# Attention and expert layer: first values projected in two halves later, clears of later stacks moved, third batch's last sum moved

### Which function is being tuned?

```
q, k, v = x @ Wq, x @ Wk, x @ Wv         # 16 heads of 8; q and k rotated by position
attn    = softmax(causal(q k^T / sqrt(8))) v @ Wo
x       = layernorm(x + attn)
g       = softmax(x @ Wr)                # 8 experts, the best two taken, weights made to sum to 1
x       = layernorm(x + sum over the two of w_e * (relu(x @ W1[e]) @ W2[e]))
```

### What was edited?

Three things. On the first batch, the projection of the values (PE) and its copies (ACT) stood behind the third M item as one step of two halves; now each half is a step of its own, one behind the tenth step of the list of maxima (the item numbered 8, as the list also holds one "MT" step) and one two steps later. POOL waits for the first `max_split` before it clears the stacks of units 2 and 3. At the end, the last Z steps of batch 2 (squares summed, scale, power, final product) all go behind tile step 79, where POOL has issued its last scatter, and the store of batch 2 goes behind the loads of both halves of batch 3.

```diff
-    steps += first[:3] + [("VF", 1, 0, 0)] + laid(*range(NG)) + first[3:M_HALF + LEAD] + stack(1, 0)
+    steps += first[:10] + [("VF", 1, 0, 0)] + first[10:12] + [("VF", 1, 0, 1)] + laid(*range(NG)) + first[12:M_HALF + LEAD]
+    steps += stack(1, 0)
...
-            73: z(1, 9, 10), 74: z(2, 4), 76: z(2, 5), 78: z(2, 6, 7, 8), 79: z(2, 9, 10)}
+            73: z(1, 9, 10), 74: z(2, 4), 76: z(2, 5), 79: z(2, 6, 7, 8, 9)}
...
-    halves = [("Z", half, 3, 0) for half in range(2)] + [("Z", half, 3, m) for half in range(2) for m in range(1, 6)]
+    halves = [("Z", half, 3, 0) for half in range(2)] + [("Z", 0, 2, 10)]
+    halves += [("Z", half, 3, m) for half in range(2) for m in range(1, 6)]
...
-            def values_first():
+            def values_first(half):
 
                 pe.wait_ge(w_in, 32)
-                for half in range(2):
-                    for t in range(4):
-                        mm = nc.tensor.matmul(opsum[half][...], xT[...], wv[:, :], ...)
-                    mm.then_inc(v_there, 1)
+                for t in range(4):
+                    mm = nc.tensor.matmul(opsum[half][...], xT[...], wv[:, :], ...)
+                mm.then_inc(v_there, 1)
...
                     if kind == "VF":
-                        for half in range(2):
-                            act.wait_ge(v_there, half + 1)
-                            nc.scalar.activation(vraw[:, 4 * half:4 * half + 4, :]..., opsum[half][:, :],
-                                                 ACT.Copy).then_inc(osb_done, 1)
+                        act.wait_ge(v_there, m + 1)
+                        nc.scalar.activation(vraw[:, 4 * m:4 * m + 4, :]..., opsum[m][:, :],
+                                             ACT.Copy).then_inc(osb_done, 1)
...
                         lay_v(g)
                         if steps is before and g == 1:
+                            pool.wait_ge(max_split, 1)
                             for later in (2, 3):
                                 clear_queries(later)
                                 stack_keys(nc.gpsimd, later)
```

More of the change, by code:

```diff
@@ L885, in project_first @@
                                      ).then_inc(proj_first, 1)
-            def values_first():
+            def values_first(half):
                 pe.wait_ge(w_in, 32)
-                for half in range(2):
-                    for t in range(4):
-                        mm = nc.tensor.matmul(opsum[half][:, P * t:P * t + P], xT[:, 512 * half + P * t:512 * half + P * t + P],
-                                              wv[:, :], start=True, stop=True, skip_group_check=True)
-                    mm.then_inc(v_there, 1)
+                for t in range(4):
+                    mm = nc.tensor.matmul(opsum[half][:, P * t:P * t + P], xT[:, 512 * half + P * t:512 * half + P * t + P],
+                                          wv[:, :], start=True, stop=True, skip_group_check=True)
+                mm.then_inc(v_there, 1)
             def pv_group(b, steps, db, g, n, part):
@@ L1113, in section @@
                     if kind == "VF":
-                        values_first()
+                        values_first(m)
                     if kind not in IN_SLOT:
@@ L1164, in section @@
                     if kind == "VF":
-                        for half in range(2):
-                            act.wait_ge(v_there, half + 1)
-                            nc.scalar.activation(vraw[:, 4 * half:4 * half + 4, :].rearrange("p a c -> p (a c)"), opsum[half][:, :],
-                                                 ACT.Copy).then_inc(osb_done, 1)
+                        act.wait_ge(v_there, m + 1)
+                        nc.scalar.activation(vraw[:, 4 * m:4 * m + 4, :].rearrange("p a c -> p (a c)"), opsum[m][:, :],
+                                             ACT.Copy).then_inc(osb_done, 1)
                     if kind == "PH" and b + db < B and m not in (2, 3, 4, 5):
```

### What does the profiler show before the change?

How to read it: one execution, slowest core, us unless ns; L and a number is a source line. 1 busy time by engine, 2 the same in 40 slices (tenths; PEclk the granted TensorE clock), 3 DMA queues, 4 the chain that set the end, 5 groups by cost and what they waited for, 6 DMA issues and landing times.

```text
span 790.9 us, 19174 instructions
## 1 busy us (share of the span) xinstructions
PE 702.5 (89%) x7212; PEld 433.3 (55%) x7212; DVE 550.8 (70%) x933; ACT 434.4 (55%) x546; POOL 273.2 (35%) x345
## 2 busy tenths in 40 slices
PE   6589998999989899999988999999988989999970
PEld 3444544445453444455434545454445989999970
DVE  7787787777878877876887786868860536422763
ACT  1025654666555466655544665646677556666640
POOL 4700011100522263034133700805400635777671
PEclk9668998999999999998999999989999999999995
DMA  4222452220200143020003322000402212234723
GB/s 124 50 55 48 118 155 56 56 56 16 42 2 2 30 94 84 14 56 3 2 2 67 101 52 47 12 2 22 142 10 59 76 56 69 91 89 112 209 87 109
DMA packets 45738, 49.01 MB, mean 62 GB/s; under 512 B 7025, under 2 KB 35697, under 8 KB 45649
## 3 DMA queue, kind: packets, MB, share of 16 engines
q1 hardware_dynamic: 39932, 36.30, 19.4%
q0 software_dynamic: 4544, 9.38, 3.4%
q10 hardware_dynamic: 1172, 2.11, 0.9%
HBM read 16.99 MB, written 13.47 MB: 39 GB/s over the span
## 4 chain that ended last, share of the span: by engine, by line
PE 62%; DVE 20%; POOL 7%; ACT 6%; issue 3%; DMA 2%; ACTq 0%; POOLq 0%; SPq 0%; DVEq 0%
PE opsum L915 14%; DVE negm L1296 11%; PE slot L999 10%; PE slot L1077 8%; PE slot L972 8%; ACT probs L1195 5%; PE opsum L1092 4%; PE slot L1092 4%; POOL wide_rope L584 3%; PE slot L1016 2%; PE slot L983 2%; PE slot L1010 1%; PE opsum L939 1%; DVE mparts L1401 1%; DMA yk<-y_rows 1%
## 5 line engine op out<-in xcount | busy, mean ns | idle before, releaser
L1195 ACT ACTIVATE probs<-slot 128x1024 f32<-128x1024 f32 (+1 forms) x320 | 297.9, 939 | 240.4 <-PE slot L1010 125.7
L1296 DVE TENSOR_REDUCE negm<-slot 128x2 f32<-128x1024 f32 (+2 forms) x320 | 354.0, 1116 | 82.1 <-PE slot L983 61.3
L915 PE MATMUL opsum<-probs,vaug 128*32 128x256 f32 (+3 forms) x2304 | 183.3, 402 | 2.3 <-ACT probs L1195 2.2
L1609 POOL DMA_INDIRECT y_rows<-xT,xins x78 | 80.8, 1036 | 96.5 <-DVE xT L1359 86.7
L972 PE MATMUL slot<-early,stq 62*128 62x512 f32 (+3 forms) x384 | 76.7, 428 | 10.1 <-DMA stq<-parts 4.5
L999 PE MATMUL slot<-stq,early 64*128 64x512 f32 (+3 forms) x384 | 79.2, 436 | 5.9 <-DVE negm L1296 3.7
L1077 PE MATMUL slot<-xinT,parts 128*128 128x128 f32 x624 | 83.3, 276 | 0.9 <-DVE xinT L1347 0.7
L972 PE MATMUL slot<-stk,stq 62*128 62x512 f32 (+3 forms) x384 | 75.5, 420 | 9.4 <-DVE negm L1296 8.6
L999 PE MATMUL slot<-stq,stk 64*128 64x512 f32 (+3 forms) x384 | 77.4, 429 | 4.9 <-DVE negm L1296 3.9
L915 PEld LDWEIGHTS opsum<-probs,vaug 128*32 128x32 f32 x2304 | 49.1, 109 | 57.2 <-issue 42.2
L1077 PEld LDWEIGHTS slot<-xinT,parts 128*128 128x128 f32 x624 | 75.9, 192 | 2.4 <-DVE xinT L1347 2.0
(11 more groups left out here) (197 smaller groups left out, 806.3 us busy)
## 6 DMA issues: line engine op xcount, KB each, us to landing
stq<-parts SPq DMA_DIRECT2D x116, 64.0 KB
xins<-x_rows SPq DMA_DIRECT2D x78, 65.0 KB, 1.8
stk<-parts SPq DMA_DIRECT2D x64, 64.0 KB
early<-parts SPq DMA_DIRECT2D x52, 64.0 KB
yk<-y_rows SPq DMA_DIRECT2D x6, 512.0 KB, 5.4
w1s<-in_L_ffn_W_dram SPq DMA_DIRECT2D x1, 2048.0 KB, 9.7
stq<-mrow SPq DMA_DIRECT2D x126, 4.0 KB
x_rows<-blank SPq DMA_DIRECT2D x30, 65.0 KB, 2.5
```

Source lines behind the costliest of these rows:

```text
L915: mm = nc.tensor.matmul(opsum[half][32 * h:32 * h + 32, 512 - w + first:512 - w + last], vaug[g][:, j, h, :], probs[k % RING][:, bank, col ...
L1195: nc.scalar.activation(probs[m % RING][:, :, 0:wide], slot[s][:, :, 0:wide], ACT.Exp, scale=SCALE).then_inc(left[s], 1)
L1296: nc.vector.tensor_reduce(dst, src, AX.X, ALU.max, negate=True).then_inc(left[s], 1)
L1609: nc.gpsimd.indirect_dma_start(y_rows, bass.IndirectOffsetOnAxis(ap=xin[k % XB][:, D:D + 1].bitcast(U32), axis=0), y[k % YB], None).then_i ...
```

### What were the times without the change?

| | before |
|---|---|
| median of 3 runs | 790.44 us (789.36 to 794.47) |
| the profiled execution, time | 792.62 us |
| its span in the trace | 790.9 us |
| PE, DVE, ACT, POOL busy | 89%, 70%, 55%, 35% |
| granted clock of PE over the span | 0.948 |

### What happened to the run time?

The kernel now needs 0.63% less time.

The changed kernel takes 785.63 us (median of 22 executions, 778.42 to 788.98); the kernel before took 792.21 us over as many (783.17 to 799.47). The ratio is 0.9937, 95% interval 0.9913 to 0.9961: about 5 us faster (3.1 to 6.9). The ratio is taken over fast executions alone, those within 1.5% of the fastest of their kernel, and the medians over all, so it is not their quotient (the medians lie 6.6 us apart). The forecast, 781.8 from 790.4, was a ratio of 0.989. A second comparison, with another six executions of the changed kernel, gave 0.9894 (0.9837 to 0.9952), so about 8 us.

What follows compares the result with a forecast made beforehand. The prediction took PE to bound the units behind the start; 790.4 less 6.3 us at the start and 1.9 us at the end gave 782.2, and a little for an earlier clock rise made it 781.8 us, range 778.5 to 786.5.

Steps and rivals of the forecast that it cites:

- The held split: At the start, POOL's memsets hold DVE's first split for 6.66 us; clears that wait for it take out 6.5 us.
- The values' hole, and what comes back: At the start, moving the values takes out 2.8 us of idle DVE; about 3 us of new gaps come back.
- The start in sum: At the start, both holes removed less the new gaps: the first E item starts about 6.3 us earlier.
- The end: At the end, with power step and last scaling behind it, the last scatter comes 1.9 us earlier, perhaps a little more.
- PE bounds the units that follow, so I expect the gain to reach the end: In the units behind the start, PE sets the pace, so the start's 6.3 us remain at the end.
- The way to the other side: Clears and constants hold the second split up to 6.5 us, values open 3.8 us, end loses 1: 792 us; slower 0.02.

### Why was the forecast right in its places and wrong in its sum?

The main cause of the gain: in the start, DVE's first split of the maxima, 128x16 elements, was held for 6.66 us by a run of four POOL memsets, and now takes 0.17 us; and at the end the last scatter lands some 4 us earlier. Adding only the wait that puts those memsets behind the split made the kernel 0.75% faster (786.24 us, ratio 0.9925, 0.9894 to 0.9955) and brought the 40th exponential 6.7 us forward (of 320 on ACT, counted from 0; its time is taken from the first row maximum on DVE). By the traces the two pieces are worth some 10 us, and 5 to 8 were measured. What the traces show for the difference is PE's clock in the long middle, which the change does not touch: it took 478.8 to 489.1 us, 0.30 us more for each us at 1.2 GHz.

- **The held split.** The prediction read the 6.66 us as POOL's memsets, since both ended within 0.04 us. Shown: with the wait alone, which moves only the memsets and what POOL does behind them, the same instruction took 0.17 us. The Trainium skill, "SBUF — State Buffer", section "SBUF: two separate sides", says that a GpSimd instruction and a VectorE instruction in a mode that uses two ports take one shared pair of ports as an exclusive lock, and that the one that comes second blocks for the whole instruction of the other. The trace agrees in kind; but DVE, begun 0.4 us into the first memset, waited through all four (6.66 us against 1.8 us each), so the lock was not had between them. That it was this lock is argued from the page; the runs show that the memsets held the split, and not by what. DVE's reductions, which read PSUM, took their usual 1.07 to 1.23 us an item in the variants where they ran beside the same memsets.
- **The values' hole, and what comes back.** The prediction took out 2.8 us of idle DVE and put back 3. Right: with the values moved the split came 2.9 us earlier than with the wait alone, yet the first exponential came at 16.3 to 16.6 us behind the first maximum, where the wait alone had it at 16.26. The gain was given back in two places. Some 2 us went between the split and the scores of the first E item, where DVE idles 1.67 us behind the first half of the values and PE projects the second. The rest went on ACT, which copies the second half, then issues four DMAs for 3.1 us, and only then takes the first exponential, whose scores had been there for 2.0 us (1.1 us with the wait alone). At the 40th the move is worth 0.1 to 0.5 us beside the wait; the change without it measured the same (783.39 us against 782.81 on one chip).
- **The start in sum.** 6.3 us were forecast; the two traces of the changed kernel show 6.8 to 7.2 at the 40th exponential.
- **The end.** 1.9 us were forecast, for a last scatter that starts earlier and takes its 4.54 us to land as before, "perhaps a little more" without the store of batch 2. From PE's last product to the end the kernels with this part take 20.4 to 20.8 us, those without it 23.7 to 24.1, some 3.3 us less. The scatter's start was sized rightly (1.7 us). Mis-sized was its landing, which now takes 2.2 us. Of the 2.3 us between, 1.0 lie in POOL's issuing instruction, which took 1.97 us with DVE's final product of batch 2 beside it and takes 0.96 us without. The other 1.3 lie behind it, where before the store of batch 2 was under way and landed 0.17 us ahead of the scatter in all four traces. Product and store were moved together, and no run parts them. For the product the traces speak: in the eight, 65 earlier scatters were issued while a DVE product of over 1.1 us was under way, and their issuing instruction ended 0.82 to 0.84 us behind the end of the product each time, however long that made it (0.99 to 1.98 us); 555 others took 0.95 to 1.06 us. For the store it is argued from the order of the landings alone. The scatter lands 4.1 us earlier, counted from PE's last product, and about 0.8 us of that come back, as the store now runs beside the last load of batch 3 (5.2 to 5.5 us in four traces, against 4.2 to 4.7 in the four without this part).
- **The step that failed** is "PE bounds the units that follow, so I expect the gain to reach the end", as if the units in between took a fixed time; the clock stood in the sum only as 0.4 us of gain, for rising sooner in the start. It did rise sooner there (24 us at 1.2 GHz ahead of the 40th exponential, 31 before). The pieces that the change touches lost about 10 us (7.0 and 3.3), more than the 8.6 forecast, and 5.0 us (3.1 to 6.9) were measured, 8 in the second comparison. Between the 40th and the last exponential, where nothing was changed, eight traces took 478.8 to 489.1 us in step with their time at 1.2 GHz (13.7 to 47.8 us, 0.30 us lost for each), and the kernel before differed from itself by 3.5 us. No wait at a batch boundary swallows the gain: the second trace of the changed kernel had 478.76 us there.
- **Why the 22 executions gained less than the pieces** can be estimated from the clock of each execution. In the two traces of each, the changed kernel has 40 us at 1.2 GHz outside the middle, the kernel before 51; with the same middle its mean clock would stand 0.007 higher. It does not: the mean over its 22 executions was 0.948, and over 35 of the kernel before, run later, 0.948 too. That leaves about 41 and 31 us in the middle, and 10 us at 0.30 are 3 us: 10 less 3 is 7, near the difference of the mean times (6.4 us). In the second comparison, both kernels on one chip, the mean clocks were 0.951 (six executions) and 0.946 (eleven), which leaves about 36 and 35 us, and there the mean times differ by 9.7 us, nearly the whole 10. Whether the change makes stretches at 1.2 GHz likelier or the 22 executions drew them is not settled.
- **The way to the other side**, clears and constants that run into the second split, did not come: that split took 0.24 us, some 2 us behind the last long memset (44.87 to 46.69).

### What carries over to other kernels?

A tiny instruction with a duration tens of times its usual one, ending with another engine's work, may be a wait on that engine, and moving that work behind it by one semaphore wait tests it; here the wait was worth as much as the reordering. Before one adds up gains along a long kernel, compare two traces of the same kernel: where the clock falls at boundaries, the untouched middle can vary by as much as the gain. A forecast of some us there needs the spread of many executions, not a sum alone (before, three executions gave 790.44 us, 22 gave 792.21).

### What did the runs show of the hardware that was not expected?

- PE's clock fell to 1.2 GHz in the middle although PE was over 90% busy there (447 of 484 us) and idled at most 1.3 us at a time between the 40th and the last exponential, in all eight traces; in the same program it stood there for 13.7 us in one execution and 47.8 in another.
- The last scatter took 4.5 us to land with a DVE product and a store of 512 KB beside it, 2.2 us without them. Such a product holds POOL's issuing instruction: begun ahead of it, and over 1.1 us long, it had the instruction end 0.82 to 0.91 us behind its own end (69 scatters in eight traces, 0.99 to 1.98 us each), where the instruction took 0.95 to 1.06 us otherwise (555).
- A run of back-to-back POOL memsets held a DVE instruction of 0.17 us to the end of the run (6.59 to 6.73 us in three traces), not for one memset of 1.8 us.
